# The low part of the context on GpSimd: one instruction of 1664 columns, or 13 of 128

### Which function is being tuned?

```python
x = x + _L0_xattn_ref(_layernorm(x), ctx_1024, ...)   # x (32, 64, 128), ctx_1024 (32, 1601, 128)
x = x + _L0_attn_ref(_layernorm(x), ...)
x = x + _L0_ffn_ref(_layernorm(x), ...)

def _L0_xattn_ref(latents, context, ...):
    lat = layernorm(latents, ln_l_w, ln_l_b)
    ctx = layernorm(context, ln_c_w, ln_c_b)
    q = (lat @ Wq) ...                 # 16 heads of 64
    k, v = jnp.split(ctx @ Wkv, 2, axis=-1) ...
    attn = jnp.einsum('bhnd,bhsd->bhns', q, k) * scale
    attn = jnp.clip(attn, -11.0, 11.0)
    attn = jax.nn.softmax(attn, axis=-1)
    out = jnp.einsum('bhns,bhsd->bhnd', attn, v)
    return out... @ Wo + bo
```

### Which lines change?

The one subtraction over `[128, 13, 128]` becomes a loop of 13 subtractions over `[128, 128]`, one for each tile. The data, the engine, the place in the program and the semaphores are as they were; the increment sits on the last of the 13.

```diff
                 def low_part(B, b):
                     pool.wait_ge(xh_hi_ready, B + 1)
-                    nc.gpsimd.tensor_tensor(xh_lo[b][:, :, :], ctx[b][:, :, :], xh_hi[b][:, :, :].bitcast(f32),
-                                            ALU.subtract).then_inc(xh_lo_ready, 1)
+                    for t in range(TILES):
+                        last = nc.gpsimd.tensor_tensor(xh_lo[b][:, t, :], ctx[b][:, t, :], xh_hi[b][:, t, :].bitcast(f32), ALU.subtract)
+                    last.then_inc(xh_lo_ready, 1)
```

### What did one profiled run look like?

One profiled execution on the slowest core, in us unless ns is written; L12 is line 12 of the kernel. 1 busy time (PEld: TensorE's weight loads), 2 busy tenths in 40 slices (PEclk: granted clock), 3 DMA queues, 4 the chain that ended last, 5 costly groups with the idle time before them and its releaser, 6 DMA issues.

```text
span 1714.9 us, 25376 instructions
## 1 busy us (share of the span) xinstructions
PE 1591.0 (93%) x7924; PEld 1290.5 (75%) x7924; DVE 1389.8 (81%) x2525; ACT 1102.4 (64%) x1396; POOL 958.5 (56%) x779
## 2 busy tenths in 40 slices
PE   7899999998999989899998999989899998999974
PEld 6677787787877778787787877868787787877853
DVE  6888888888888878888788888878888888887742
ACT  4666666676666766666676666767666676667631
POOL 5455755566664565655556664565656556673222
PEclk9999999999999999999999999999999999999985
DMA  3010101001110001011001111000111001000000
GB/s 152 20 35 33 35 33 36 2 34 37 33 37 32 15 25 34 36 33 37 12 24 36 34 36 34 15 23 34 37 33 37 19 16 35 34 15 13 16 15 2
DMA packets 21423, 52.26 MB, mean 30 GB/s; under 512 B 4329, under 2 KB 12690, under 8 KB 20882
## 3 DMA queue, kind: packets, MB, share of 16 engines
q1 hardware_dynamic: 21266, 50.32, 8.7%
HBM read 49.00 MB, written 1.18 MB: 29 GB/s over the span
## 4 chain that ended last, share of the span: by engine, by line
PE 56%; DVE 16%; POOL 14%; issue 10%; ACT 3%; DVEq 0%; ACTq 0%; POOLq 0%
PE out_ps L1025 20%; PE score_ps L1025 20%; POOL ctx L273 8%; DVE p_lo L836 7%; PE bank_a L1121 4%; POOL rstd L267 2%; PE bank_a L1190 2%; PE bank_b L1077 2%; POOL att L694 2%; POOL att L669 2%; DVE expo L1010 1%; DVE xt_lo L855 1%; PE bank_b L1110 1%; PE bank_a L1182 1%; PE bank_b L1182 1%
## 5 line engine op out<-in xcount | busy, mean ns | idle before, releaser
L836 DVE TENSOR_TENSOR p_lo<-expo,p_hi 128x1024 fp32r<-128x1024 f32 (+1 forms) x416 | 607.0, 1459 | 35.8 <-ACT p_hi L733 25.1
L819 ACT ACTIVATE expo<-score_ps 128x1024 f32<-128x1024 f32 (+1 forms) x416 | 427.3, 1027 | 247.9 <-PE score_ps L1025 246.5
L733 ACT CAST p_hi<-expo 128x1024 fp32r<-128x1024 f32 (+1 forms) x416 | 433.8, 1043 | 107.0 <-DVE expo L1010 96.6
L1010 DVE TENSOR_SCALAR expo<-expo 128x1024 f32<-128x1024 f32 (+1 forms) x416 | 360.0, 865 | 144.3 <-ACT expo L819 144.3
L273 POOL TENSOR_SCALAR ctx<-ctx,neg_mean,rstd 128x127 f32<-128x127 f32 (+1 forms) x416 | 334.1, 820 | 3.9
L1025 PE MATMUL score_ps<-q_hi,xt_hi 128*128 128x512 f32 (+1 forms) x832 | 297.6, 439 | 39.8 <-DVE q_lo L888 39.8
L1025 PE MATMUL out_ps<-p_hi,xh_hi 128*128 128x512 f32 (+1 forms) x832 | 270.5, 407 | 30.0 <-DVE p_lo L836 26.9
L1025 PE MATMUL out_ps<-p_lo,xh_hi 128*128 128x512 f32 (+1 forms) x832 | 264.1, 399 | 0.0
L1025 PE MATMUL score_ps<-q_hi,xt_lo 128*128 128x512 f32 (+1 forms) x832 | 263.1, 398 | 0.0
L1025 PE MATMUL score_ps<-q_lo,xt_hi 128*128 128x512 f32 (+1 forms) x832 | 262.9, 398 | 0.0
L1025 PE MATMUL out_ps<-p_hi,xh_lo 128*128 128x512 f32 (+1 forms) x832 | 261.8, 396 | 0.0
(11 more groups left out here) (181 smaller groups left out, 1906.4 us busy)
## 6 DMA issues: line engine op xcount, KB each, us to landing
ctx<-in_ctx SPq DMA_DIRECT2D x32, 768.0 KB
shared<-recip_row SPq DMA_DIRECT2D x32, 512.0 KB, 3.5
kept_sb<-in_kept SPq DMA_DIRECT2D x1, 1412.0 KB
once_sb<-in_once SPq DMA_DIRECT2D x1, 1161.0 KB, 8.1
project_sb<-in_project SPq DMA_DIRECT2D x1, 1090.0 KB, 5.3
ctx<-in_ctx SPq DMA_DIRECT2D x32, 32.5 KB
xq<-in_x SPq DMA_DIRECT2D x16, 64.0 KB, 3.8
res<-in_x SPq DMA_DIRECT2D x16, 64.0 KB, 3.6
```

The lines of the kernel that those rows point to most:

```text
L733: nc.scalar.copy(p_hi[i % P_BUFFERS][0:m, :], e_buffer(parity, i)[0:m, :]).then_inc(p_hi_ready, 1)
L819: nc.scalar.activation(e_buffer(it.parity, i)[0:m, :], score_ps[i % 2][0:m, :], ACT.Exp).then_inc(exp_ready, 1)
L836: nc.vector.tensor_tensor(p_lo[k][0:m, :], e_buffer(parity, i)[0:m, :], p_hi[k][0:m, :].bitcast(f32), ALU.subtract).then_inc(p_lo_ready, 1)
L1010: nc.vector.tensor_scalar(e, e, float(np.exp(-CLIP)), float(np.exp(CLIP)), ALU.max, ALU.min).then_inc(clipped, 1)
```

### What were the times without the change?

| what | before |
|---|---|
| time, median of 3 runs (lowest to highest) | 1717.04 us (1716.42 to 1718.44) |
| span of the profiled execution (the page gives no other time for it) | 1714.9 us |
| PE (TensorE matmul) busy | 1591.0 us, 93% |
| DVE (VectorE) busy | 1389.8 us, 81% |
| ACT (ScalarE) busy | 1102.4 us, 64% |
| POOL (GpSimd) busy, instructions | 958.5 us, 56%, 779 |
| chain of work that ended last, by engine | PE 56%, DVE 16%, POOL 14%, issue 10%, ACT 3% |
| longest wait of POOL at line 642, total | 147.4 us in 30 times, for DVE's xh_hi |

### What happened to the run time?

The kernel now needs 0.86% more time.

The changed kernel takes 1731.2 us (median of 4 runs, 1730.3 to 1733.7) against 1716.7 us (1716.0 to 1718.4): ratio 1.0086, 95% interval 1.0072 to 1.01. The profiled span goes from 1714.9 to 1728.9 us, 14.0 us longer.

A forecast was written before the change was run, and what follows sets the result against it. GpSimd bounds from step 18 to iteration end, TensorE the first half. GpSimd's chain 4.3 us later, about 3.4 us returned, leaves about 1 us in some 15 iterations, 15 us: 1732 us, 8 in 10 between 1698 and 1775 us.

The forecast's parts named there:

- GpSimd sets the pace from step 18 to the end of an iteration, and the low part of the odd batch at step 3 has slack: From step 18 ScalarE and TensorE wait for GpSimd (2.74 us idle); a longer low part at step 3 costs nothing.
- Thirteen at 0.45 to 0.99 us, likely 10 us: The 13 short subtractions take 6 to 13 us, likely 10, against 5.65 us, making GpSimd's chain 4.3 us later.
- The upper price: 0.99 us for each short subtraction, as tile normalisations take beside a busy VectorE.
- VectorE's stall of about 3 us goes, and VectorE runs 2 to 3 us ahead: Splitting the long subtraction removes VectorE's stall, about 3 us, putting VectorE some 2 to 3 us ahead.
- Part comes back through the normalisations: Six or seven of eight GpSimd normalisations run at 0.45 instead of 0.99 us, returning about 3.4 us.
- About 1 us stays in each of 15 iterations, 15 us in all: Net loss after the normalisations' return: about 1 us in each of some 15 iterations, 15 us.
- What VectorE's freedom is worth: VectorE runs dry sooner, so normalisations go faster, about 3.4 us; no gain of its own was forecast for the beginning.
- The way to the other side: Short subtractions fit VectorE's pauses, 6 us in all; about 1.5 us saved each iteration, 1694 us; faster by over 0.2%: 0.27.

### Why was the prediction right, and which steps were off?

The forecast was 1732 us and slower; the kernel went from 1716.7 to 1731.2 us. The main cause: at step 18 of an iteration's 26, where GpSimd makes the low part of the next even batch, thirteen short subtractions start anew beside a busy VectorE and wait behind its instructions, 12.15 us instead of 5.65 us. Part of that, 1.6 us in eight iterations and 2.1 us in six, reaches GpSimd's subtraction of the attention's maximum ("the subtraction" from here on), for which ScalarE, VectorE and TensorE wait in turn. Over 14 iterations that is 25.2 us; 8.7 us gained before that, in the first two iterations, and 2.6 us elsewhere leave 13.9 us. With only the even batch split, the one at step 18, the profiled execution showed the same 22.18 us from low part to subtraction (22.73 in five of 14), and that kernel ended 1.46% above the one before; with only the odd batch split the stretch stayed at 20.61 us and the kernel ended 0.26% below it.

- **GpSimd sets the pace from step 18 to the end of an iteration, and the low part of the odd batch at step 3 has slack: held.** TensorE's wait behind the subtraction grew from 2.74 to 6.28 us, and with the odd batch alone split the kernel lost nothing although its low part doubled, 4.15 to 8.4 us.
- **Thirteen at 0.45 to 0.99 us, likely 10 us: too small.** It was 12.15 us, 0.93 us each. The upper price, taken from short normalisations beside a busy VectorE, was nearly reached on average, but no subtraction costs the average: in the iteration shown seven took 0.45 to 0.48 us and six 0.91 to 2.37 us. The first two took 2.37 and 2.34 us, each through a clip and a low part of VectorE's that followed each other without a gap.
- **VectorE's stall of about 3 us goes, and VectorE runs 2 to 3 us ahead: only in part.** The clip that took 3.65 us takes 0.66 us, but later clips and low parts beside the short subtractions got longer (0.95 instead of 0.68 us, 1.48 instead of 1.23 us, and more), and VectorE ended its work of the stretch 1.8 us sooner after the low part's start, 18.54 against 20.31 us.
- **Part comes back through the normalisations: held, and larger.** Forecast were 3.4 us; they gave 4.34 us (7.89 to 3.55), and the divisions a further 0.99 us in the iteration shown. All eight ran beside an idle VectorE, more because they began later (18.67 instead of 12.76 us after the low part's start) than because VectorE was done 1.8 us sooner.
- **About 1 us stays in each of 15 iterations, 15 us in all: the step that failed.** It was 1.8 us on average in 14 iterations, 25.2 us: the low part was 2.15 us longer than forecast, and only part of that came back.
- **What VectorE's freedom is worth: put in only as quieter normalisations.** At the beginning GpSimd has no subtraction yet that others wait for, and there 8.7 us were gained, with VectorE busy for 6.6 us less; TensorE's higher granted clock has a part in it (its busy time fell by 3.4 us). The prediction had no such term. This, the 2.6 us elsewhere and the mis-sized 1 us nearly cancel, so that 1732 us lies so close to 1731.2 us owes something to chance.
- **The way to the other side, GpSimd's short pieces slipping into VectorE's pauses so that 1.5 us of each iteration is saved: it did not come about.** With the low part in four pieces the kernel did get faster, 1711.1 us, 0.38% below the one before, but by another way: the stretch from low part to subtraction still grew, by 0.2 us on average, and the lead of the beginning was 7.0 us.

How much of the step-18 loss is GpSimd's own time and how much is waiting: where nothing disturbs it, the split low part takes 5.44 us and the single one 3.72 us. So of the 6.50 us by which the low part grew, 1.7 us are its own and 4.8 us are more waiting (6.7 us of the 12.15 against 1.9 us of the 5.65). Two runs bear on it. Adding a power of 2.1 us over 8 columns behind the single long subtraction lengthened the stretch by 0.5 us; so the own 1.7 us explain the smaller part of the loss, by estimate 0.4 us. Cutting four of VectorE's six clips in the stretch to one column brought the thirteen from 12.15 to 9.21 us and the stretch from 22.18 to 20.30 us. The waiting behind VectorE is the larger part; its exact share of the 1.6 to 2.1 us is not shown.

A clip of 0.66 us took 3.65 us under the long subtraction, and a subtraction of 0.45 us took 2.37 us behind VectorE's clip and low part. The Trainium skill, SBUF — State Buffer, section "SBUF: two separate sides", has a lock for this: GpSimd shares a pair of ports with those VectorE instructions that have two inputs in SBUF or run in a mode with two ports, and whichever starts first holds it to its end. The trace agrees that each engine waits for the other, and that a subtraction can end 0.3 us after the VectorE instruction it waited for; the 2.37 us span two VectorE instructions and not one.

Open: why VectorE's clip comes just ahead of GpSimd's divisions in six iterations, whose stretch grows by 2.1 us, and 0.35 us behind them in the eight that grow by 1.6 us; and where three untraced runs with only the even batch split, at 1743 us, spent 7.5 us more than the traced one at 1735.8 us.

### What carries over to other kernels?

When two engines hold each other up, the length of an instruction bears on who waits: here one long instruction stalled the other engine (by 3 us), and many short ones waited again and again (12.15 us for 5.44 us of work). Price a split at both ends, with the slow and the fast duration of a short instruction on the same engine in the same stretch, and then ask stage by stage which of the two engines others wait for; here the same split gained at the beginning and lost in the iterations behind it. Try a few pieces before many: four kept most of the gain (7.0 of 8.7 us) and about a tenth of the loss (0.2 of 1.8 us an iteration, on average).

### What did the runs show of the hardware that was not expected?

- A GpSimd instruction that has been taken up can be held through two VectorE instructions that follow each other directly: in the kernel after, one lasted from 908.42 to 910.79 us, through a clip and the low part of the weights behind it, for work of 0.45 us. All 15 low parts at step 18 that run beside VectorE begin so (2.36 to 2.37 us). It is not always so: the subtraction at 914.31 us ended 0.32 us after such a clip, and the low part of the weights behind that clip took 1.48 instead of 1.21 us. What decides is not shown. The aggregation of statistics on VectorE (912.70 to 913.65 us) did not hold up the subtractions beside it, which took 0.45 and 0.46 us.
- One instruction of 128 columns takes 0.443 us undisturbed and one of 1664 columns 3.717 us, which gives 2.13 ns a column and 0.17 us a start. Pieces of 256 and 512 columns, 0.72 and 1.27 us undisturbed, fit that. The Trainium skill, GPSIMD Engine Reference, section 3.1, has about 2.6 cycles an element for two inputs, by its 1.2 GHz an estimate of 2.17 ns, and the trace agrees.
- After TensorE's longer idle time (6.28 us) the granted clock was at its lower level, 1.2 GHz, for some 5 us (0.50 until 942.06 us, 0.83 on average from 936.78 to 953.26 us). In the kernel before, behind 2.74 us of idle time, the first two pairs of matmuls still took 0.72 and 0.63 us; then the lower level came there too, with three pairs of 1.05 us (932.22 to 934.98 us). Its matmuls in the kernel after, two at a time, from the timeline, ahead of the idle time and behind it:

```profile
929.88 0.61 PE L1026 MATMUL out_ps<-p_hi,xh_lo 128*128 128x512 f32 x2
936.78 1.22 PE L1026 MATMUL score_ps<-q_hi,xt_hi 128*128 128x512 f32 x2 [6.28 <-DVE q_lo L889]
...
942.61 0.71 PE L1026 MATMUL score_ps<-q_hi,xt_hi 128*128 128x512 f32 x2
```

  It cost next to nothing here: from the subtraction to the next low part at step 3 both kernels take 22.1 to 22.9 us in nearly every iteration, 22.4 us on average in both. TensorE's wait for the attention's division fell from 6.7 to 0.5 us over these iterations, so the slower matmuls seem to have filled time in which it would have waited.
